# Graph attention on eight cores: another order for TensorE's preparations, another split of the layer norm, and the bias inside the matrix that turns the sums

## The chip, the cores and the metric

The kernel runs on all 8 cores of one Trainium2 chip. Each core computes one graph of the batch, all run the same program on their own data, and none talks to another. The metric is the device time in microseconds (us) of the slowest core; lower is better.

## The reference, cut to what matters

```python
h = jnp.maximum(_layernorm(x, axis=-1), 0.0)          # x: (8, 1500, 64), one graph per core
feats = jnp.einsum('bnf,hfo->bhno', h, kernel)        # 4 heads of 16
f_self = jnp.einsum('bnf,hfd->hbnd', h, attention_kernel)
f_other = jnp.einsum('bnf,hfd->hbdn', h, attention_kernel_2)
masked = a_h * jnp.einsum('hbnd,hbdm->hbnm', f_self, f_other)   # a_h: adjacency, 1500 x 1500
masked = jnp.where(masked >= 0, masked, 0.2 * masked) / jnp.sqrt(jnp.float32(ATT))
attn = softmax(masked + jnp.where(a_h == 0, -1e9, 0.0)) * (a_h != 0)
out = x + jnp.maximum(jnp.einsum('bhnm,bhmo->bhno', attn, feats) + bias, 0)
```

## The kernel before, in words

A core splits its 1500 nodes into 12 tiles of 125 rows, and into 3 chunks of 4 tiles (500 nodes). The main loop has 72 steps: for each of the 3 chunks of target nodes, for each of the 12 source tiles, for each of 2 pairs of heads. A step `i` passes through three engines. TensorE (PE) writes the scores of two heads to one of three slots in PSUM (`first_scores`, L793 with `self_4k`). VectorE (DVE) adds the mask and takes the maximum with zero in place (`relu_mask`, L615). TensorE adds a second product on top (`second_scores`, L793 with `self_k`), and ScalarE (ACT) takes the exponential to `probs` (`exps`, L490). For each source tile TensorE then adds `feats` times `probs` into `acc_ps`, in two halves of the columns (`sum_half`, L833: four heads, each a matmul in float32). The feature block has a column of ones, so that row 16 of each head's 32 rows of `acc_ps` holds the softmax's denominator.

Each engine works through its own queue in the order of the program. PE's queue at iteration `i` is: the second scores of `i`, the first scores of `i+2` (which wait until the exponential of `i-1` has freed the slot), one half sum, and then whatever `PREP_AT` puts there.

What TensorE prepares goes through one bank, `prep_ps`. `hT` is the transposed, normalised input of a chunk (`make_hT`, L739, read by ACT at L464). `proj` are the projections of chunks 1 and 2 (L743); ACT reads them at L467 (`high`) and DVE takes the rest (`low`, L607). `feats` is at L747, read by ACT at L470. `norm` (L759) and `top` (L763) are a check on the size of the numbers, which sets `flag`. `turn` (L772) transposes the sums of a finished chunk. `PREP_AT` says in which iteration each is queued on PE; ACT follows in the same iteration, DVE two later. Chunk 0 is prepared ahead of the loop.

Ahead of the loop the layer norm is done in two groups: the 4 tiles of chunk 0 (`x_loaded[0]`), and the 8 others (`x_loaded[1]`). DVE computes mean, centred values, squares and variance; POOL (GpSimd) raises to the power -0.5 (`rstd`, L367); DVE scales chunk 0 (`norm_scale`, L570), POOL the others. PE multiplies zeros meanwhile (`warm`, L841, L845 and L854).

A finished chunk ends like this (`end`): ACT copies `acc_ps` to `acc_sb` (L503), PE turns it (four transposes), and DVE divides by the denominator; then come bias, maximum with zero and the addition of `x`. For the first two chunks these three are POOL's (`finish`), in the last one DVE's, in two halves.

## Time and profile before

| | us |
|---|---|
| Median of 3 runs of the kernel | 120.39 |
| Lowest and highest of them | 120.35, 121.78 |
| The profiled execution, its own time | 119.6 |
| Its span (slowest core, core 2) | 117.6 |
| Spans of all cores | 117.4 to 117.6 |
| DVE, start of the first `relu_mask` | 13.97 |
| PE, first second scores (step 0) | 15.42 |
| DVE, start of the last `relu_mask` | 108.0 |

The span runs from the first to the last instruction of the slowest core; 2.0 us of the profiled execution's time lie outside it. The profile gives PE as busy in 93% of the span, DVE in 85%, ACT in 69%, POOL in 43%. PE's busy time counts overlapping records once and includes the drain of each matmul, so 93% does not mean that the array works all that time.

### The profile page before, as it was taken

To read this page: it belongs to the slowest core of one execution; us is meant where nothing else is said; L and a number is where in the kernel's file an instruction comes from. 1 tells how busy PE (TensorE), PEld (TensorE's weight loads), DVE (VectorE), ACT (ScalarE), POOL (GpSimd) and SP (SyncE) were. 2 spreads that over 40 slices of the span, in tenths; PEclk is the share of its full clock that TensorE was granted. 3 is DMA by queue.
4 is the path that set the end of the run, shared out by engine and by line. 5 is a ranking of instruction groups with operands and counts; after the bars stand their busy time and mean duration, and the time that the engine had idled before them with its cause. 6 is when DMAs were issued, how large, how long until landed. Compare 5 with 4: busy or idle time off the path is not lost.

```text
span 117.6 us, 2448 instructions; the slowest of 8 cores (117.4 to 117.6 us)
## 1 busy us (share of the span) xinstructions
PE 109.1 (93%) x954; PEld 40.7 (35%) x954; DVE 100.0 (85%) x116; ACT 81.1 (69%) x90; POOL 50.3 (43%) x79
## 2 busy tenths in 40 slices
PE   5999997999999999999999999999999999999920
PEld 2334532225353333334333333333333332333210
DVE  5869998967969999997999999999799997999150
ACT  4014457885868788886878888788688866788620
POOL 6662999347430999898999500000052000000000
PEclk9999999999999999999999999999999999999998
DMA  3899931338679958127000000000000000020002
GB/s 62 185 178 348 365 114 46 90 76 289 202 229 310 297 215 297 60 33 321 0 0 6 0 0 0 6 0 0 0 0 6 0 0 0 6 89 0 3 8 56
DMA packets 4098, 11.45 MB, mean 97 GB/s; under 512 B 690, under 2 KB 2866, under 8 KB 4082
## 3 DMA queue, kind: packets, MB, share of 16 engines
q1 hardware_dynamic: 4082, 11.24, 31.1%
q8 instruction: 9, 0.15, 0.5%
q14 instruction: 7, 0.06, 0.2%
HBM read 9.82 MB, written 0.39 MB: 87 GB/s over the span
## 4 chain that ended last, share of the span: by engine, by line
PE 82%; ACT 6%; DVE 4%; DMA 2%; issue 1%; POOL 1%; ACTq 0%
PE score_ps L793 36%; PE acc_ps L833 33%; PE score_ps L743 3%; ACT probs L490 3%; DMA x_sb<-x 2%; PE prep_ps L743 2%; PE prep_ps L747 2%; ACT acc_sb L503 2%; PE prep_ps L772 1%; PE prep_ps L739 1%; POOL rstd L367 1%; PE prep_ps L759 1%; ACT hT L464 1%; ACT high L467 1%; PE score_ps L854 1%
## 5 line engine op out<-in xcount | busy, mean ns | idle before, releaser
L615 DVE SCALAR_TENSOR_TENSOR score_ps<-score_ps,mask 125x1000 f32<-125x1000 f32 x72 | 84.4, 1206 | 5.0 <-PE score_ps L793 2.4
L490 ACT ACTIVATE probs<-score_ps 125x1000 f32<-125x1000 f32 (+1 forms) x73 | 72.1, 992 | 15.5 <-PE score_ps L793 12.3
L833 PE MATMUL acc_ps<-probs,feats 125*32 125x250 f32 x576 | 45.1, 386 | 0.7 <-ACT acc_sb L503 0.5
L793 PE MATMUL score_ps<-self_k,other_k 64*125 64x500 f16 x144 | 30.5, 421 | 0.0
L793 PE MATMUL score_ps<-self_4k,other_k 64*125 64x500 f16 x144 | 28.9, 398 | 1.0 <-ACT probs L490 0.8
L388 POOL TENSOR_SCALAR mask<-adj_f 125x500 bf16<-125x500 f32 x36 | 21.7, 625 | 9.1 <-DMA adj_f<-adj_t 8.5
L793 PEld LDWEIGHTS score_ps<-self_k,other_k 64*125 64x125 f16 x144 | 9.5, 129 | 27.3 <-issue 14.2
L833 PEld LDWEIGHTS acc_ps<-probs,feats 125*32 125x32 f32 x576 | 11.5, 108 | 18.1 <-issue 17.0
L793 PEld LDWEIGHTS score_ps<-self_4k,other_k 64*125 64x125 f16 x144 | 9.5, 129 | 12.9 <-ACT probs L490 10.1
L427 POOL TENSOR_TENSOR res<-res,bias_bc 125x256 f32<-125x256 f32 x2 | 1.5, 730 | 19.8 <-DVE res L634 19.8
L464 ACT ACTIVATE hT<-prep_ps 64x500 f32<-64x500 f32 x3 | 1.7, 581 | 8.6 <-PE prep_ps L739 8.6
L841 PE MATMUL score_ps<-warm 128*128 128x500 bf16 x14 | 6.0, 622 | 1.2 <-DVE warm L657 1.2
L378 POOL TENSOR_SCALAR self_4k<-self_k 128x1000 f16<-128x1000 f16 x2 | 5.4, 2722 | 3.7 <-DMA self_k<-low 3.6
L411 POOL TENSOR_TENSOR norm_sq<-clipped 128x500 bf16<-128x500 f16 x6 | 6.1, 1021 | 0.5
L367 POOL TENSOR_TENSOR rstd<-var_e,half_neg 125x4 f32<-125x4 f32 x3 | 3.4, 1140 | 3.1 <-DVE var_e L564 3.1
L629 DVE RECIPROCAL rec<-prep_ps 125x16 f32<-125x16 f32 (+1 forms) x3 | 0.7, 241 | 4.1 <-PE prep_ps L772 4.1
L408 POOL TENSOR_SCALAR clipped<-high 128x500 f16<-128x500 f16 x6 | 3.6, 604 | 0.5
L467 ACT ACTIVATE high<-score_ps 128x500 f16<-128x500 f32 x4 | 2.3, 587 | 2.0 <-PE score_ps L743 2.0
L743 PE MATMUL score_ps<-hT,w_scaled 128*128 128x500 f32 x8 | 3.6, 591 | 0.0
L841 PEld LDWEIGHTS score_ps<-warm 128*128 128x128 bf16 x14 | 1.9, 146 | 4.4 <-issue 3.2
L607 DVE TENSOR_TENSOR low<-prep_ps,high 128x500 f16<-128x500 f32 x2 | 1.4, 679 | 1.6 <-ACT high L467 1.6
L503 ACT ACTIVATE acc_sb<-acc_ps,tiny 128x500 f32<-128x500 f32 (+1 forms) x4 | 2.2, 569 | 0.8 <-PE acc_ps L833 0.8
(73 smaller groups left out, 50.7 us busy)
## 6 DMA issues: line engine op xcount, KB each, us to landing
adj_f<-adj_t SPq DMA_DIRECT2D x8, 1000.0 KB, 8.9
adj_f<-adj_t SPq DMA_DIRECT2D x4, 250.0 KB, 6.9
x_sb<-x SPq DMA_DIRECT2D x1, 256.0 KB, 5.0
out<-res SPq DMA_DIRECT2D x2, 128.0 KB, 1.8
other_k<-high SPq DMA_DIRECT2D x4, 62.5 KB, 3.8
other_k<-low SPq DMA_DIRECT2D x4, 62.5 KB, 3.8
self_k<-high SPq DMA_DIRECT2D x4, 62.5 KB, 2.9
self_k<-low SPq DMA_DIRECT2D x4, 62.5 KB, 2.4
```

The source lines that it names most:

```text
L367: nc.gpsimd.tensor_tensor(rstd[:, t], var_e[:, t], half_neg[:, t], ALU.pow).then_inc(ln_g, 1)
L378: nc.gpsimd.tensor_scalar(self_4k[:, k, :, :], self_k[:, k, :, :], 4.0, None, ALU.mult)\
L388: nc.gpsimd.tensor_scalar(mask[:, u, :], adj_f[0:P, g % ADJ_RING, CN * m:CN * m + CN], -1.0, MASK, ALU.add, ALU.mult).then_inc(mask_made, 1)
L408: nc.gpsimd.tensor_scalar(clipped[:, :], high[:, n, :], CLIP, -CLIP, ALU.min, ALU.max)\
L411: nc.gpsimd.tensor_tensor(norm_sq[:, n, :], clipped[:, :], clipped[:, :], ALU.mult)\
L490: nc.scalar.activation(probs[:, i % RING, :, part], score_ps[0:P, i % SLOTS, :, part], ACT.Exp, scale=EXP_SCALE).then_inc(exp_made, 1)
L503: nc.scalar.activation(acc_sb[:, part], acc_ps[:, part], ACT.Identity, bias=tiny[:, :])\
L615: nc.vector.scalar_tensor_tensor(bank, bank, 0.0, mask[:, i // PAIRS, :].unsqueeze(1).to_broadcast([P, 2, CN]), ALU.max, ALU.add).then_inc ...
L743: return mm(bank[:, 0:CN], w_scaled[:, first:first + 128], hT[:, cols(k)], start=True, stop=True)
L793: ins = mm(score_ps[0:P, i % SLOTS, hh, 0:CN], other_k[rows(hh), m // JT, pr, tile(m % JT)], moving[rows(hh), c, pr, :], start=first, stop ...
L833: ins = mm(acc_ps[32 * h:32 * h + OC, part], feats[:, m, h, :], probs[:, (PAIRS * u + pr) % RING, hh, part], start=m == 0 and half == 0, s ...
L841: mm(score_ps[:, SLOTS - 1, 1, 0:CN], warm[:, 0:128], warm[:, :], start=True, stop=True)
```

## The change

It has these parts.

- **Tables.** `PREP_AT` becomes three tables, `PE_AT`, `ACT_AT` and `DVE_AT`. A preparation is now queued on PE ahead of the half sum of its iteration. The projection of chunk 1 and both `feats` are cut in halves, two iterations apart. In nine iterations (`NO_SUM`) there is no half sum, and each is made up for by two in one later iteration (`TWO_SUMS`).
- **Ahead of the loop on PE.** The transposes of chunk 1 move ahead of the early `feats` and of the first scores of step 0; two of the four `warm` matmuls between the first scores of steps 0 and 1 go; the first half of chunk 1's projection stands where the transposes stood.
- **Layer norm.** The mean is no instruction of its own. The 8 later tiles are centred ahead of `norm_scale` instead of behind it. Their squares and sums of squares are eight small ACTIVATEs on ACT, four ahead of the reading of `hT` of chunk 0 and four behind it. `w_scaled` moves from DVE to ACT. `make_tiny` moves from iteration 4 to the front.
- **Ends.** PE no longer transposes: it multiplies by `turner`, a copy of the identity into whose denominator rows SP (SyncE's DMA queue) has written the bias (four DMAs of 16 numbers, and a wait on `turner_made` in front of them). The turned sums then hold sum + bias x denominator. DVE takes the maximum with zero and the product with `rec` in one instruction; one addition of `x` is left.
- **Check.** The six matmuls of `norm` go to four groups of 32 output rows in turn instead of all to the first; `top` has 128 rows instead of 32.

```diff
-PREP_AT = {0: ("proj", 1), 2: ("hT", 2), 4: ("proj", 2), 6: ("feats", 1), 10: ("feats", 2), 60: ("norm",), 63: ("top",)}
-ACT_LAG, DVE_LAG = 0, 2
+PE_AT = {0: ("proj", 1, 1), 1: ("hT", 2), 3: ("proj", 2), 6: ("feats", 1, 0), 8: ("feats", 1, 1),
+         11: ("feats", 2, 0), 13: ("feats", 2, 1), 60: ("norm",), 63: ("top",)}
+ACT_AT = {1: ("hT", 2), 3: ("proj", 2), 8: ("feats", 1), 13: ("feats", 2)}
+DVE_AT = {1: ("proj", 1), 5: ("proj", 2), 62: ("norm",), 65: ("top",)}
+NO_SUM, TWO_SUMS = (3, 6, 8, 11, 13, 26, 50, 60, 69), (5, 9, 12, 15, 17, 28, 52, 62, 70)
...
+            sp.wait_ge(turner_made, 1)
+            for h in range(H):
+                row = OC * h + D
+                sp.dma_start(turner[row:row + 1, OC * h:OC * h + D], bias[:, D * h:D * h + D])\
+                  .then_inc(turner_biased, 16)
...
+            nc.scalar.activation(turner[:, :], ident[:, :], ACT.Copy).then_inc(turner_made, 1)
+            def square_tiles(k):
+                act.wait_ge(centred_made, 4)
+                for t in range(JT * k, JT * k + JT):
+                    nc.scalar.activation(squared[:, t, :], centred[:, t, :], ACT.Square, accum_out=var_s[:, t:t + 1])\
+                      .then_inc(squares, 1)
+            nc.scalar.activation(w_scaled[:, :], w_sb[:, 0:FEATS], ACT.Copy, scale=SCALE).then_inc(w_scaled_made, 1)
+            square_tiles(1)
             read_hT(0)
+            square_tiles(2)
...
+            read_hT(1)
             act.wait_ge(early_made, len(EARLY) + 1)
             act.wait_ge(zero_made, 2)
             read_feats(0, early_feats)
-            read_hT(1)
+            prepare(("proj", 1))
             for i in range(STEPS):
...
-            norm_stats(0)
+            make_tiny()
+            norm_centre(0)
+            first_var()
             norm_eps(0)
-            nc.vector.tensor_scalar(w_scaled[:, :], w_sb[:, 0:FEATS], SCALE, None, ALU.mult).then_inc(const_v, 1)
+            norm_centre(1)
             norm_scale()
-            norm_stats(1)
+            norm_eps(1)
+            norm_eps(2)
...
-                    nc.vector.tensor_tensor(r, o[:, :, :, 0:D], rec[:, t, :].unsqueeze(3).to_broadcast([P, tiles, H, D]),
-                                            ALU.mult).then_inc(out_v, 1)
+                    nc.vector.scalar_tensor_tensor(
+                        r, o[:, :, :, 0:D], 0.0, rec[:, t, :].unsqueeze(3).to_broadcast([P, tiles, H, D]),
+                        ALU.max, ALU.mult).then_inc(out_v, 1)
...
-                    ins = nc.tensor.transpose((turned_late if late else turned)[:, j, :], acc_sb[:, tile(j)], ident[:, :])
+                    ins = mm((turned_late if late else turned)[:, j, :], acc_sb[:, tile(j)], turner[:, :], start=True,
+                             stop=True)
...
+                    group = slice(32 * (n % 4), 32 * (n % 4) + 32)
-                    ins = mm(prep_ps[0:32, 0:CN], ones, norm_sq[:, n, :], start=n == 0, stop=n == SPLITS - 1)
+                    ins = mm(prep_ps[group, 0:CN], ones, norm_sq[:, n, :], start=n < 4, stop=n + 4 >= SPLITS)
...
-                if i >= 2:
-                    sum_half((i - 2) // 2, i % 2)
-                if i in PREP_AT:
-                    prepare(PREP_AT[i])
+                if i in PE_AT:
+                    prepare(PE_AT[i])
+                for _ in range(0 if i < 2 or i in NO_SUM else 2 if i in TWO_SUMS else 1):
+                    sum_half(half // 2, half % 2)
+                    half += 1
```

On DVE, from the first centring to the scaling of chunk 0. Before:

```order
L550 TENSOR_REDUCE sums<-x_sb 125x4
L552 TENSOR_SCALAR mean<-sums 125x4
L554 TENSOR_TENSOR centred<-x_sb,mean 125x256
L557 TENSOR_TENSOR squared<-centred 125x256
L559 TENSOR_REDUCE var_s<-squared 125x4
L564 TENSOR_SCALAR var_e<-var_s 125x4
L664 TENSOR_SCALAR w_scaled<-w_sb 128x640
L570 TENSOR_TENSOR normed<-centred,rstd 125x256
L550 TENSOR_REDUCE sums<-x_sb 125x8
```

And now, with each row's waits (`x_loaded_1` is the load of the 8 later tiles, `ln_g` the power from POOL):

```order
8 L574 TENSOR_REDUCE sums<-x_sb 125x4 [waits x_loaded_0]
9 L576 SCALAR_TENSOR_TENSOR centred<-sums,x_sb 125x256 [waits centred_made]
10 L583 TENSOR_TENSOR squared<-centred 125x256 [waits centred_made]
11 L585 TENSOR_REDUCE var_s<-squared 125x4 [waits ln_v]
12 L593 TENSOR_SCALAR var_e<-var_s 125x4 [waits ln_v]
13 L574 TENSOR_REDUCE sums<-x_sb 125x8 [waits x_loaded_1]
14 L576 SCALAR_TENSOR_TENSOR centred<-sums,x_sb 125x512 [waits centred_made]
15 L599 TENSOR_TENSOR normed<-centred,rstd 125x256 [waits ln_g]
```

The reduction and the centring of the 8 later tiles now stand in front of the scaling that chunk 0 waits for.

On PE, from chunk 0's projections to the second scores of step 1. Before:

```order
4 L743 MATMUL score_ps<-hT,w_scaled 128x500 x4
5 L747 MATMUL score_ps<-w_sb,hT 125x64 x4
6 L793 MATMUL score_ps<-self_4k,other_k 125x500 x2
7 L854 MATMUL score_ps<-warm 128x500 x4
8 L793 MATMUL score_ps<-self_4k,other_k 125x500 x2
9 L739 MATMUL prep_ps<-ident,normed 64x125 x4
10 L793 MATMUL score_ps<-self_k,other_k 125x500 x2
11 L793 MATMUL score_ps<-self_4k,other_k 125x500 x2
12 L743 MATMUL prep_ps<-hT,w_scaled 128x500
```

And now:

```order
4 L769 MATMUL score_ps<-hT,w_scaled 128x500 x4
5 L764 MATMUL prep_ps<-ident,normed 64x125 x4
6 L773 MATMUL score_ps<-w_sb,hT 125x64 x4
7 L830 MATMUL score_ps<-self_4k,other_k 125x500 x2
8 L892 MATMUL score_ps<-warm 128x500 x2
9 L830 MATMUL score_ps<-self_4k,other_k 125x500 x2
10 L769 MATMUL prep_ps<-hT,w_scaled 128x250
11 L830 MATMUL score_ps<-self_k,other_k 125x500 x2
12 L830 MATMUL score_ps<-self_4k,other_k 125x500 x2
13 L769 MATMUL prep_ps<-hT,w_scaled 128x250
```

The transposes moved from behind the first scores of step 1 to ahead of those of step 0, and the projection of chunk 1 is in two pieces.

On PE, at iteration 26, where the first chunk's sums are turned. Before:

```order
92 L793 MATMUL score_ps<-self_4k,other_k 125x500 x2
93 L833 MATMUL acc_ps<-probs,feats 32x250 x4
94 L772 MATMUL prep_ps<-ident,acc_sb 125x128 x4
95 L793 MATMUL score_ps<-self_k,other_k 125x500 x2
96 L793 MATMUL score_ps<-self_4k,other_k 125x500 x2
```

And now, through iteration 28:

```order
90 L830 MATMUL score_ps<-self_4k,other_k 125x500 x2
91 L801 MATMUL prep_ps<-turner,acc_sb 125x128 x4
92 L830 MATMUL score_ps<-self_k,other_k 125x500 x2
93 L830 MATMUL score_ps<-self_4k,other_k 125x500 x2
94 L870 MATMUL acc_ps<-probs,feats 32x250 x4
95 L830 MATMUL score_ps<-self_k,other_k 125x500 x2
96 L830 MATMUL score_ps<-self_4k,other_k 125x500 x2
97 L870 MATMUL acc_ps<-probs,feats 32x250 x8
```

The half sum of iteration 26 moved behind the turning, to iteration 28, and the turning is a matmul in float32 instead of a transpose.

## Rows read from the trace of the kernel before

**Rows 1.** Timeline of PE, two steady steps (start us, us, engine, line, operation)
```profile
38.27 0.42 PE L793 MATMUL score_ps<-self_k,other_k 64*125 64x500 f16 x2
38.53 0.38 PE L793 MATMUL score_ps<-self_4k,other_k 64*125 64x500 f16 x2
38.84 0.63 PE L833 MATMUL acc_ps<-probs,feats 125*32 125x250 f32 x8
39.39 0.42 PE L793 MATMUL score_ps<-self_k,other_k 64*125 64x500 f16 x2
...
40.71 0.43 PE L793 MATMUL score_ps<-self_k,other_k 64*125 64x500 f16 x2
```

**Rows 2.** Timeline of ACT in the same stretch
```profile
38.73 1.00 ACT L490 ACTIVATE probs<-score_ps 125x1000 f32<-125x1000 f32 x1 [0.31 <-PE score_ps L793]
```

**Rows 3.** Timeline of DVE ahead of the loop
```profile
5.33 0.17 DVE L564 TENSOR_SCALAR var_e<-var_s 125x4 f32<-125x4 f32 x1
...
6.95 0.43 DVE L570 TENSOR_TENSOR normed<-centred,rstd 125x256 f32<-125x256 f32 x1 [0.93 <-POOL rstd L367]
7.29 0.68 DVE L550 TENSOR_REDUCE sums<-x_sb 125x8 f32<-125x512 f32 x1
...
8.21 0.69 DVE L554 TENSOR_TENSOR centred<-x_sb,mean 125x512 f32<-125x512 f32 x1
```

**Rows 4.** SP's queue (the second load of x), and x's landings on core 2
```profile
1.86 0.57 SPq L293 DMA_DIRECT2D x_sb<-x  x1
...
DMA to landing us min/median/max: 2.5/3.7/5.0
```

**Rows 5.** x's landings on core 0, which has the shortest
```profile
DMA to landing us min/median/max: 2.1/3.1/4.1
```

**Rows 6.** Timeline of PE ahead of the loop
```profile
1.24 6.01 PE L841 MATMUL score_ps<-warm 128*128 128x500 bf16 x14 [1.24 <-DVE warm L657]
...
7.94 1.01 PE L845 MATMUL score_ps<-warm 128*128 128x500 bf16 x4
8.87 3.59 PE L743 MATMUL score_ps<-hT,w_scaled 128*128 128x500 f32 x8
12.30 0.98 PE L747 MATMUL score_ps<-w_sb,hT 128*125 128x64 f32 x8
13.21 0.43 PE L793 MATMUL score_ps<-self_4k,other_k 64*125 64x500 f16 x2
...
14.87 0.62 PE L739 MATMUL prep_ps<-ident,normed 125*64 125x125 f32 x4
15.42 0.42 PE L793 MATMUL score_ps<-self_k,other_k 64*125 64x500 f16 x2
```

**Rows 7.** Timeline of ACT ahead of the loop and at its first steps
```profile
8.14 0.58 ACT L464 ACTIVATE hT<-prep_ps 64x500 f32<-64x500 f32 x1 [6.07 <-PE prep_ps L739]
9.98 0.59 ACT L467 ACTIVATE high<-score_ps 128x500 f16<-128x500 f32 x1 [1.26 <-PE score_ps L743]
...
13.32 0.38 ACT L470 ACTIVATE feats<-score_ps 125x256 f32<-125x256 f32 x1 [0.23 <-PE score_ps L747]
```

**Rows 8.** Timeline of PE: the second scores of step 19
```profile
43.15 0.42 PE L793 MATMUL score_ps<-self_k,other_k 64*125 64x500 f16 x2
```

**Rows 9.** Timeline of PE: feats of chunk 1, and what follows them
```profile
26.49 1.08 PE L747 MATMUL prep_ps<-w_sb,hT 128*125 128x64 f32 x8
27.50 0.42 PE L793 MATMUL score_ps<-self_k,other_k 64*125 64x500 f16 x2
```

**Rows 10.** Timeline of PE: the first turning, and what follows it
```profile
53.20 0.70 PE L772 MATMUL prep_ps<-ident,acc_sb 128*125 128x128 f32 x4
53.83 0.42 PE L793 MATMUL score_ps<-self_k,other_k 64*125 64x500 f16 x2
```

**Rows 11.** Timeline of PE: the six matmuls of norm, and what follows them
```profile
96.08 1.01 PE L759 MATMUL prep_ps<-norm_sq,head_ones 128*32 128x500 bf16 x4
...
97.45 0.42 PE L793 MATMUL score_ps<-self_k,other_k 64*125 64x500 f16 x2
```

More of the change, by code:

```diff
@@ L95, in gat_program @@
         tiny = sb("tiny", [128, 1], f32)
+        turner = sb("turner", [128, 128], f32)
         half_neg = sb("half_neg", [P, TILES], f32)
@@ L166, in gat_program @@
         ln_v = sem("ln_v")
+        centred_made = sem("centred_made")
+        var_made = sem("var_made")
         ln_g = sem("ln_g")
+        squares = sem("squares")
+        w_scaled_made = sem("w_scaled_made")
         normed_made = sem("normed_made")
@@ L239, in early_bank @@
             return score_ps[:, n // 2, n % 2, :]
-        USES = [("hT", 0), ("hT", 1)]
+        USES = [("hT", 0), ("hT", 1), ("proj", 1)]
         for s in range(STEPS):
-            if s in PREP_AT:
-                USES.append(PREP_AT[s])
+            if s in PE_AT and PE_AT[s][:2] not in USES:
+                USES.append(PE_AT[s][:2])
             if s % CHUNK_STEPS == TURN_LAG and s >= CHUNK_STEPS:
@@ L682, in _ @@
             go = by_flag(dve)
-            for n, part in ((0, 0), (0, 1), (1, 0), (0, 2), (1, 1), (0, 3), (1, 2), (1, 3)):
+            for n, part in ((0, 0), (0, 1), (0, 2), (1, 0), (1, 1), (1, 2)):
                 end(CHUNKS - 1 + n, part)
@@ L740, in make_hT, with make_proj, make_feats @@
                 ins.then_inc(prep_made, 1)
-            def make_proj(k, first, bank):
-                return mm(bank[:, 0:CN], w_scaled[:, first:first + 128], hT[:, cols(k)], start=True, stop=True)
-            def make_feats(k, bank):
-                for j in range(JT):
+            def make_proj(k, first, bank, part=slice(0, CN)):
+                at = slice(CN * k + part.start, CN * k + part.stop)
+                return mm(bank[:, part], w_scaled[:, first:first + 128], hT[:, at], start=True, stop=True)
+            def make_feats(k, bank, tiles=range(JT)):
+                for j in tiles:
                     ins = mm(bank[0:P, H * D * j:H * D * (j + 1)], hT[:, tile(JT * k + j)], w_sb[:, FEATS:],
@@ L776, in prepare @@
             def prepare(use):
-                prep_free(pe, use)
+                part = use[2] if len(use) > 2 else None
+                if not part:
+                    prep_free(pe, use[:2])
                 if use[0] == "hT":
@@ L780, in prepare @@
                 elif use[0] == "proj":
-                    pe.wait_ge(hT_made, use[1] + 1)
-                    make_proj(use[1], PLAIN, prep_ps).then_inc(prep_made, 1)
+                    if not part:
+                        pe.wait_ge(hT_made, use[1] + 1)
+                    ins = make_proj(use[1], PLAIN, prep_ps, slice(0, CN) if part is None else HALVES[part])
+                    if part != 0:
+                        ins.then_inc(prep_made, 1)
                 elif use[0] == "feats":
-                    make_feats(use[1], prep_ps).then_inc(prep_made, 1)
+                    ins = make_feats(use[1], prep_ps, range(2 * part, 2 * part + 2))
+                    if part:
+                        ins.then_inc(prep_made, 1)
                 elif use[0] == "norm":
@@ L850, in _ @@
                 make_proj(0, 128 * (PAIRS * side + pr), early_bank(n)).then_inc(early_made, 1)
+            make_hT(1)
             make_feats(0, early_feats).then_inc(early_made, 1)
             first_scores(0)
-            for n in range(WARM_HT):
+            for n in range(WARM_HT // 2):
                 mm(score_ps[:, SLOTS - 1, 1, 0:CN], warm[:, 0:128], warm[:, :], start=True, stop=True)
             first_scores(1)
-            make_hT(1)
+            prepare(("proj", 1, 0))
+            half = 0
             for i in range(STEPS + 2):
```

91 lines of the change are left out of this document (43 added, 48 removed).

## The prediction

> **What bounds the kernel now.** I read the timeline of the steady part first. Two steps take 40.71 - 38.27 = 2.44 us [rows 1], 1.22 each. The chain runs through two engines: second scores at 38.27; their exponential starts 0.46 later, at 38.73, and takes 1.00 [rows 2]; the first scores that need its slot follow; then a half sum; then the second scores two steps on. PE's own work in a step is 0.26 (second scores, to 38.53) + 0.31 (first scores, to 38.84) + 0.55 (half sum, to 39.39) = 1.12 [rows 1]. So PE has 0.1 us a step to spare, and what is put into its queue beyond that moves everything behind it, one for one. Then I read the front: step 0's second scores start at 15.42 [rows 6]. From there to step 19's, at 43.15 [rows 8], are 27.73 us for 19 steps, against 19 x 1.22 = 23.2 in steady state. The change can win in the 15.4 us before the loop, in these 4.5 us of excess, at the two turnings and at `norm`.
>
> **Ahead of the loop: DVE's queue now waits for the second load of x.** Before, DVE finished chunk 0's variance at 5.33 + 0.17 = 5.50, waited for POOL's power and scaled chunk 0 at 6.95; only then came the 8 later tiles, at 7.29, with no wait in front of them [rows 3]. That load was issued at 1.86 and landed 5.0 us later, at 6.86 [rows 4]; on core 0 the longest landing is 4.1, which makes 5.96 [rows 5]. Now the reduction (0.68) and the centring (0.69) of the 8 tiles stand in front of the scaling, behind that load. With 0.04 us between dependent instructions: 6.86 + 0.04 + 0.68 + 0.03 + 0.69 + 0.04 = 8.34 for the scaling, against 6.95: 1.4 us later. By core 0's landing it is 7.44, 0.5 later. The metric is the slowest core, and I take 1.4. The mean that disappears (some 0.2) saves nothing, since the wait is for the load. `make_tiny` goes into DVE's idle time ahead of the first load of x.
>
> Behind the scaling stands the old chain: the reading of `hT` starts 8.14 - 6.95 = 1.19 later [rows 3, 7]. ACT must by then be through four squares of 64 columns. No row shows one. ACT takes 0.58 for 500 columns and 0.38 for 256 [rows 7], so 0.2 per 244 columns, and about 0.22 for 64; the upper bound is 0.38 each, plus as much again if the summed output costs an instruction. Four make 0.9, 1.5 or 3.0 us, so a delay of 0, 0.3 or 1.8. I take 0.05. The other four squares fit between 8.14 + 0.58 = 8.72 and the first `high` at 9.98 [rows 7], a gap of 1.26; later ones gain 0.25 per `high` back. The Trainium skill, page "ScalarE: Activation LUTs", section "What ACT_TABLE_LOAD costs", gives 186 ns + 0.833 ns per element, with 93 ns overlap back to back: an estimate of 0.24 + 3 x 0.15 = 0.68 for four, with which the sum would be 0.05 less. `w_scaled` on ACT (640 columns, some 0.7 by the same slope) and `turner` lie in ACT's idle time before 8.14.
>
> So the reading of `hT` (call its end T, before 8.72) ends at 8.72 + 1.45 = 10.17.
>
> **From T to step 0.** Four projections start 0.15 behind T and last 12.30 - 8.87 = 3.43 [rows 6]. Then, before: `feats` 0.91 (12.30 to 13.21), first scores, `warm`, first scores, transposes 0.55 (14.87 to 15.42), and second scores at 15.42 = T + 6.69 [rows 6]. Now: transposes end at T + 4.12, `feats` at T + 5.03, so the first scores of step 0 are at T + 5.03 instead of 13.21 = T + 4.49. Two `warm` take 0.47, and first scores that had to wait 0.36, so those of step 1 are at T + 5.86. A preparation costs its records and about 0.17 for the change-over (the turning: 0.63 for four records of 0.11 [rows 10]; `feats`: 1.01 for eight [rows 9]). A half projection is two records of half of 3.43 / 8, 0.21 each [rows 6], so 0.60. Step 0's second scores are then at T + 6.82. That is +0.13. POOL makes `normed` of chunk 1 while the four projections run, so the transposes don't wait for it.
>
> **Steps 0 to 19.** PE's own work before: 19 scores x 0.57 + 17 half sums x 0.56 + projections 2 x 1.02 + transposes 0.55 + `feats` 2 x 1.01 (27.50 - 26.49, [rows 9]) = 24.9; measured 27.73, so PE waited 2.8. Now: 19 x 0.57; 12 steps with sums of 0.56 and 5 joined second halves at 0.47 (an estimate: no change-over); half projection 0.60, transposes 0.55, projection 1.03, four half `feats` of 0.58: 24.4. The waits, walked through the three queues: ACT must read `proj` of chunk 1 ahead of the first exponential. The half projection ends at T + 8.1, the reading at 8.7, the exponential at 9.6, and only then can step 3's first scores go, 1.4 us after PE is free for them. Behind that each first scores that follow a short iteration wait 0.1 to 0.3, for 1.5 in all. That makes 24.4 + 2.9 = 27.3: -0.45. At step 14 the order is 1.1 ahead, but two half sums are still owed, and the iterations 15 and 17 pay them. Bounds: no waits at all, 24.4 (-3.3); every read in front of an exponential late by its own length again (0.6, twice), +0.8.
>
> **The turnings.** The transposes cost 53.83 - 53.20 = 0.63 for four [rows 10]. A float32 matmul is two records where a transpose is one: `feats` has 8 records for 4 products, 1.01 in all [rows 9], and the same weights' width (125). So a turning costs about 4 x 0.11 = 0.44 more, 1.07; the moving side of 128 columns instead of 64 adds at most 4 x 0.05 = 0.2. Two joined half sums save 0.09. +0.35 each, +0.7 for two (bounds 0, if the passes are hidden in the wait for `acc_sb`, and 1.1). DVE's part stays as long; POOL's three additions were under nobody's wait.
>
> **Norm, top, the last steps.** Six matmuls in one column group cost 97.45 - 96.08 = 1.37 [rows 11]. The half sums show what four groups do: eight records of 250 float32 columns in 0.55 [rows 1]. In groups the six make two rounds: 2 x 0.21 + 0.14 = 0.55, -0.8. The reduction to `top` (0.6 on DVE) was behind the six before; now it delays one mask by 0.6, which the two sums of iteration 62 cover. `top` with 128 columns: +0.1. The sum moved from 69 to 70: second scores of 70 sooner, those of 71 0.1 later: 0. In the last end, each turning of two tiles costs 0.2 more, and each half has one dependent instruction (0.3) less; the second half starts behind the first on DVE: +0.06.
>
> **The sum.** +1.4 +0.05 +0.13 -0.45 +0.7 -0.8 +0.1 +0.06 = +1.2. On the profiled execution: 119.6 + 1.2 = 120.8, a span of 118.8. The median of the runs is 0.8 above the profiled time, so 120.39 + 1.2 = **121.6**.
>
> **The rivals.**
> (a) The load lands as on core 0 everywhere: the front costs 0.5 instead of 1.4: 120.7. For it: only core 2 shows 5.0. Against: one of eight late is enough.
> (b) Faster than before: the new order lets PE run without the long wait at step 3. It decides once steps 0 to 19 win more than 1.65 instead of 0.45. With two thirds of the bound of 3.3, the time is 121.6 + 0.45 - 2.2 = 119.9; with all of it, 118.8. Against: the queue on ACT has the reading of `proj` in front of the first exponential, and nothing goes past it.
> (c) PE's clock falls while it waits for `normed`. The zeros end at 1.24 + 6.01 = 7.25 [rows 6], the transposes now start near 8.9: 1.65 us idle. The first 14 `warm` matmuls took 6.01 / 14 = 0.43 each, the later four 1.01 / 4 = 0.25 with their drain [rows 6]: the levels of 1.2 and 2.4 GHz. At the lower one the projections alone take 3.4 more: 125.0. Before, PE had no such gap in its front. The Trainium skill, page "TensorE: Matmul & The Clock Gate", Part 1, says the low clock is the default and activity releases it; by it a fall would cost the same 3.4.
> (d) The squares are slow (1.5 or 3.0 for four): +0.3 to +1.8, so 121.9 to 123.3.
> (e) The turning costs no more than the transposes (the change does not do what its form says): 120.9.
>
> **How the numbers follow.** Forecast 0.45 (121.6, with 121.1 to 122.2 around it); (a) 0.15; (b) 0.15, of which 0.03 under 118.0; (c) 0.06; (d) 0.11; (e) 0.08. The range leaves out (c), the upper half of (d), and the better half of (b): 119.7 to 122.8. A measurement of this kernel can tell about 2%, 2.4 us. Faster by more: 0.04. Slower by more (over 122.8): (c) and half of (d), 0.12. Within: 0.84.
>
> **What the profile would show.** Right: DVE's reduction of 8 tiles starts on the landing of x, and chunk 0's scaling at about 8.3; PE's second scores of step 0 at 17.0; step 3's first scores with a wait of over 1 us on ACT; 27.3 us from step 0 to step 19; turnings of about 1.07; `norm` 0.55. Wrong: scaling at about 7.0, or steps 0 to 19 in under 26.5 us, or a granted clock under 1 in the front. The forecast falls if the first mask starts before 15 us, or if the loop gives back in PE's waits what I have counted as its work.

## The result and the profile after

| | before | after |
|---|---|---|
| median of 12 runs, us | 120.37 (119.65 to 121.78) | 121.60 (121.12 to 122.30) |
| ratio | | 1.0116, 95% interval 1.0094 to 1.0138 |
| profiled execution, us | 119.6 | 121.39 |
| its span, slowest core, us | 117.6 | 119.7 |

The change costs 1.2 us by the two medians, and 1.2% (1.4 us) by the ratio, which counts only executions in which neither half of the chip ran behind the other. The prediction named 121.6, and 121.6 came. That was luck: the eight cores stopped doing the same thing, and the number is made of other terms than the forecast's. The spans of the cores, with the mean clock that TensorE was granted:

```profile
core 0: 119.3 us, clock 0.980
...
core 2: 117.7 us, clock 0.996
...
core 7: 119.7 us, clock 0.983
```

Cores 1, 2, 5 and 6 end at 117.6 to 117.9; before, all eight ended at 117.4 to 117.6. There the change costs 0.2 to 0.5. Cores 0, 3, 4 and 7 end at 119.3 to 119.7, with a mean clock of 0.98. The metric is the slowest core, so these four set the time. The clock row of the page, which shows core 7 in slices of 3 us, says where it was low:

```profile
PEclk9996899999999999999999999999999999999998
```

The first digits under 9, a 6 and an 8, are the stretch from 9 to 15 us: the front. Windows of core 7 (busy time and count of PE, PEld, DVE, ACT, POOL, then the clock, DMA share, GB/s) narrow it down:

```profile
9.80:13.10 3.30, 3.30 (x6) 1.50 (x5) 0.44 (x1) 1.79 (x10) 3.16 (x4) 0.50 0.99 366
13.10:16.00 2.90, 2.90 (x14) 1.60 (x12) 2.32 (x4) 1.82 (x5) 2.75 (x6) 1.00 0.83 301
```

From 9.8 to 13.1 it is 0.50, which is 1.2 of 2.4 GHz, and in 3.3 us, all of them busy, PE has 6 matmul records where core 2 has 10 in the same window. Why PE had been waiting is in DVE's queue. Core 7's timeline there, which answers to [rows 3]:

```profile
5.52 0.17 DVE L593 TENSOR_SCALAR var_e<-var_s 125x4 f32<-125x4 f32 x1
7.06 0.69 DVE L574 TENSOR_REDUCE sums<-x_sb 125x8 f32<-125x512 f32 x1 [1.37 <-DMA x_sb<-x]
7.78 0.69 DVE L576 SCALAR_TENSOR_TENSOR centred<-sums,x_sb 125x512 f32<-125x512 f32 x1
8.39 0.42 DVE L599 TENSOR_TENSOR normed<-centred,rstd 125x256 f32<-125x256 f32 x1
```

And the second load of x on that core, issue and landing, as in [rows 4]:

```profile
L303 SPq DMA_DIRECT2D x_sb<-x x1: 561/561/561, 1.9 to 1.9; - x1
...
DMA to landing us min/median/max: 2.9/4.0/5.2
```

Issued at 1.86, landed 5.2 later, at 7.04; the reduction that waits for it starts at 7.06, and chunk 0's scaling behind it at 8.39 (forecast: "about 8.3"). POOL's power started at 5.78, took 1.03 and was done at 6.81. What this does to PE on core 7:

```profile
1.24 5.61 PE L878 MATMUL score_ps<-warm 128*128 128x500 bf16 x14 [1.24 <-DVE warm L683]
8.96 0.59 PE L764 MATMUL prep_ps<-ident,normed 125*64 125x125 f32 x4 [2.11 <-DVE normed L599]
9.38 1.54 PE L882 MATMUL score_ps<-warm 128*128 128x500 bf16 x4
10.72 4.72 PE L769 MATMUL score_ps<-hT,w_scaled 128*128 128x500 f32 x8
...
18.68 0.42 PE L830 MATMUL score_ps<-self_k,other_k 64*125 64x500 f16 x2
```

The zeros end at 6.85, PE idles for 2.11, does the transposes of chunk 0, and the clock falls during the next zeros: 1.54 where [rows 6] have 1.01, and 4.72 for the projections where they have 3.59. Now the same engine on core 2, whose clock stayed up, with the places that answer to [rows 8], [rows 10] and [rows 11]:

```profile
1.24 4.50 PE L878 MATMUL score_ps<-warm 128*128 128x500 bf16 x14 [1.24 <-DVE warm L683]
8.69 0.59 PE L764 MATMUL prep_ps<-ident,normed 125*64 125x125 f32 x4 [2.95 <-DVE normed L599]
...
10.04 3.59 PE L769 MATMUL score_ps<-hT,w_scaled 128*128 128x500 f32 x8
...
16.73 0.42 PE L830 MATMUL score_ps<-self_k,other_k 64*125 64x500 f16 x2
...
19.56 0.42 PE L830 MATMUL score_ps<-self_4k,other_k 64*125 64x500 f16 x2 [1.22 <-ACT probs L499]
...
43.78 0.42 PE L830 MATMUL score_ps<-self_k,other_k 64*125 64x500 f16 x2
...
53.27 1.14 PE L801 MATMUL prep_ps<-turner,acc_sb 128*125 128x128 f32 x8 [0.23 <-ACT acc_sb L512]
54.34 0.42 PE L830 MATMUL score_ps<-self_k,other_k 64*125 64x500 f16 x2
...
96.77 0.40 PE L786 MATMUL prep_ps<-norm_sq,head_ones 128*32 128x500 bf16 x4
96.99 0.38 PE L786 MATMUL prep_ps<-norm_sq,plain_ones 128*32 128x500 bf16 x2
97.30 0.43 PE L830 MATMUL score_ps<-self_k,other_k 64*125 64x500 f16 x2
```

One thing stands out against a simple story: core 2 idled **longer** than core 7, 2.95 against 2.11 us, and kept its clock.

With the second scores of a step as milestones, the two traces stand like this (us; the forecast is the prediction's terms added up to that step):

| milestone (a number: second scores of that step) | before, core 2 | after, core 2 | moved | forecast | after, core 7 | moved (before: core 7) |
|---|---|---|---|---|---|---|
| scaling of chunk 0 | 6.95 | 8.13 | +1.18 | +1.4 | 8.39 | +1.52 |
| 0 | 15.42 | 16.73 | +1.31 | +1.58 | 18.68 | +3.34 |
| 19 | 43.15 | 43.78 | +0.63 | +1.13 | 45.72 | +2.65 |
| 31 | 58.70 | 59.63 | +0.93 | +1.48 | 61.57 | +2.94 |
| 60 | 94.89 | 96.02 | +1.13 | +1.83 | 97.95 | +3.14 |
| 68 | 106.03 | 106.33 | +0.30 | +1.13 | 108.26 | +2.30 |
| end | 117.56 | 117.74 | +0.18 | +1.2 | 119.66 | +2.23 |

From step 0 on the columns of cores 2 and 7 run in parallel. The whole difference between them, 1.95 us at step 0, is there before the loop begins: 0.26 from a later load of x, and 1.69 in the stretch where core 7 has the lower clock.

### The profile page after: what moved, and what is told of

Its sections match the earlier page's. It is cut to its first block, busy times and chain, and to the rows that moved or that the text cites. A ratio compares the mean times of both kernels' runs of the same rounds, so it can differ in the third digit from the quotient of the medians.

```text
span 119.7 us, 2483 instructions; the slowest of 8 cores (117.6 to 119.7 us)
## 1 busy us (share of the span) xinstructions
PE 109.5 (92%) x966; PEld 43.1 (36%) x966; DVE 98.6 (82%) x110; ACT 83.8 (70%) x108; POOL 46.3 (39%) x75
## 4 chain that ended last, share of the span: by engine, by line
PE 82%; ACT 6%; DMA 4%; DVE 3%; issue 1%; SPq 1%; ACTq 0%
PE score_ps L830 37%; PE acc_ps L870 31%; DMA x_sb<-x 4%; PE score_ps L769 4%; ACT probs L499 3%; PE prep_ps L801 3%; PE prep_ps L773 2%; PE prep_ps L769 2%; ACT acc_sb L512 2%; PE prep_ps L764 1%; PE score_ps L882 1%; ACT high L476 1%; PE score_ps L773 1%; DVE sums L574 1%; DVE centred L576 1%
## 5 line engine op out<-in xcount | busy, mean ns | idle before, releaser
L870 PE MATMUL acc_ps<-probs,feats 125*32 125x250 f32 x576 | 43.4, 384 | 0.2 <-ACT probs L499 0.2
L404 POOL TENSOR_SCALAR mask<-adj_f 125x500 bf16<-125x500 f32 x36 | 21.2, 608 | 7.9 <-DMA adj_f<-adj_t 7.1
L870 PEld LDWEIGHTS acc_ps<-probs,feats 125*32 125x32 f32 x576 | 12.5, 108 | 17.1 <-issue 14.8
L441 POOL TENSOR_TENSOR res<-res,x_sb 125x256 f32<-125x256 f32 x2 | 1.5, 732 | 23.3 <-DVE res L663 23.3
L769 PE MATMUL score_ps<-hT,w_scaled 128*128 128x500 f32 x8 | 4.7, 744 | 0.0
L801 PE MATMUL prep_ps<-turner,acc_sb 128*125 128x128 f32 x20 | 3.0, 288 | 0.9 <-ACT acc_sb L512 0.8
L764 PE MATMUL prep_ps<-ident,normed 125*64 125x125 f32 x12 | 1.8, 272 | 2.1 <-DVE normed L599 2.1
L521 ACT ACTIVATE squared<-centred 125x64 f32<-125x64 f32 x8 | 1.9, 243 | 2.4 <-DVE centred L576 2.4
```

The costliest lines, as they stand in the source:

```text
L404: nc.gpsimd.tensor_scalar(mask[:, u, :], adj_f[0:P, g % ADJ_RING, CN * m:CN * m + CN], -1.0, MASK, ALU.add, ALU.mult).then_inc(mask_made, 1)
L769: return mm(bank[:, part], w_scaled[:, first:first + 128], hT[:, at], start=True, stop=True)
L801: ins = mm((turned_late if late else turned)[:, j, :], acc_sb[:, tile(j)], turner[:, :], start=True, stop=True)
L870: ins = mm(acc_ps[32 * h:32 * h + OC, part], feats[:, m, h, :], probs[:, (PAIRS * u + pr) % RING, hh, part], start=m == 0 and half == 0, s ...
```

## The experiments

Two accounts were open. **Theory C**: PE's idle time in front of chunk 0's transposes costs it its clock (the granted level falls from 2.4 to 1.2 GHz) on some cores, and that is the 1.2 us. The rival, **W**: it is waits and work, as the prediction had summed them.

**1. Fill the gap with zeros.** Six more `warm` matmuls ahead of chunk 0's transposes (`WARM`; `WARM_HT` are the four behind them), nothing else. The ratios from here on are each to the kernel before on the same chip.

```diff
-WARM, WARM_HT = 14, 4
+WARM, WARM_HT = 20, 4
```

> The changed kernel with 20 instead of 14 zero matmuls in front of chunk 0's transposes, so that TensorE idles about 1.3 us less there; nothing else. Theory C (the time is lost because TensorE's clock falls behind that gap in some cores, 1.5 us each, and the slowest core counts): no core, or at most one, has a granted clock near 0.98; the kernel lands at 120.5 to 120.9, a ratio to before of about 1.003. Rival W (the sum on record: the wait for the load, the turnings and so on make the whole +1.2, and the clock is not needed): it stays at 121.6, ratio 1.010 to 1.012.

Measured: 119.72 against 119.63 for the kernel before on the same chip, ratio 1.0002 (0.9985 to 1.0018), where theory C had expected 1.003. The load of x was late here too, with chunk 0's scaling at 7.35 to 8.72. But no core's clock fell in the front, and seven cores span 117.2 to 117.7. Core 6, the one with the latest scaling (8.72), spans 118.5; its PE:

```profile
1.24 6.79 PE L878 MATMUL score_ps<-warm 128*128 128x500 bf16 x20 [1.24 <-DVE warm L683]
9.29 0.59 PE L764 MATMUL prep_ps<-ident,normed 125*64 125x125 f32 x4 [1.25 <-DVE normed L599]
9.71 1.01 PE L882 MATMUL score_ps<-warm 128*128 128x500 bf16 x4
```

Idle 1.25, and the later zeros in 1.01. Six useless matmuls buy the 1.2 us back: theory C. W, which had the ratio at 1.010 to 1.012, is out.

**2. Take the cause away.** Chunk 0's scaling goes ahead of the mean of the late tiles; the squares and the last `norm_eps` move behind what they would now hold up.

```diff
             norm_eps(0)
-            norm_centre(1)
             norm_scale()
+            norm_centre(1)
             norm_eps(1)
-            norm_eps(2)
...
                 relu_mask(i)
+                if i == 0:
+                    norm_eps(2)
...
-            square_tiles(1)
             read_hT(0)
-            square_tiles(2)
+            square_tiles(1)
             for n in range(len(EARLY)):
...
                 read_high(n, early_bank(n))
+            square_tiles(2)
```

> The changed kernel with chunk 0 scaled in front of the reduction and centring of the 8 later tiles again, the eight squares behind the reading of hT (four ahead of the first high, four behind the last), and the last var_e behind the first mask. Both theories expect chunk 0's scaling at 6.8 instead of 8.1. Theory C: TensorE has no long gap, no core's clock falls, and the rest of the change wins 0.9 to 1.1 against before: 119.3 to 119.5, ratio 0.991 to 0.993. Rival W: the front gives back 1.4 of its sum, 120.2, ratio 0.998.

Measured: 118.15 against 119.63, ratio 0.9873 (0.9846 to 0.9900), spans 115.6 to 116.3 on all eight cores, no fallen clock. The scaling starts at 6.09 to 6.60, earlier than in the kernel before (6.81 to 6.95), and now waits for POOL's power and no longer for the second load of x, which lands between 5.7 and 7.0. Core 2's scaling, and its second scores of step 0:

```profile
6.10 0.43 DVE L599 TENSOR_TENSOR normed<-centred,rstd 125x256 f32<-125x256 f32 x1 [1.16 <-POOL rstd L383]
```

```profile
14.76 0.43 PE L831 MATMUL score_ps<-self_k,other_k 64*125 64x500 f16 x2
```

Both theories had it less fast. Three things moved at once here: the scaling, the squares and the last `norm_eps`. From the end of `hT`'s reading to step 0 it takes 6.77 to 6.83, against 6.77 to 6.98 on the cores of the kernel after that kept their clock, so the squares and `norm_eps` are worth 0.2 at most, and the rest is the scaling. This version beats both kernels and is what experiments 4 to 10 start from.

**3. Give the kernel before the same wait.** Only its DVE order changes: mean and centring of the late tiles ahead of chunk 0's scaling.

```diff
@@ norm_stats @@
+                if group:
+                    norm_scale()
                 dve.wait_ge(ln_v, n + 3)
@@ the engine's order @@
-            norm_scale()
             norm_stats(1)
```

> The kernel before with one thing moved: the reduction, the mean and the centring of the 8 later tiles stand in front of the scaling of chunk 0, so that it waits for the second load of x as in the changed kernel. Theory C: scaling at 8.3 to 8.6, 1.4 to 1.6 later, and the clock falls in some cores for another 1.5: 122.9 to 123.6, ratio 1.021 to 1.027, with granted clocks near 0.98 in some cores. Rival W: 121.8, ratio 1.012, all clocks at 0.99 or more.

Measured: 122.19 against 119.63, ratio 1.0214 (1.0188 to 1.0240). The scaling starts at 7.5 to 8.4. Six cores keep their clock and span 117.8 to 118.9; cores 0 and 6 lose it and span 120.1 and 119.8. Core 6:

```profile
1.24 4.93 PE L842 MATMUL score_ps<-warm 128*128 128x500 bf16 x14 [1.24 <-DVE warm L659]
8.47 1.01 PE L740 MATMUL prep_ps<-ident,normed 125*64 125x125 f32 x4 [2.29 <-DVE normed L572]
9.28 1.87 PE L846 MATMUL score_ps<-warm 128*128 128x500 bf16 x4
```

Idle 2.29, transposes 1.01 instead of 0.59, zeros 1.87 instead of 1.01. One wait, put into the old kernel, costs it 2.6 us: 0.4 to 1.5 as delay on the cores that keep their clock, 2.6 and 2.4 on the two that don't. The ratio lies at the lower end of theory C's range (1.021 to 1.027), and W, with 1.012 and no clock under 0.99, is out here too. The other parts of the change, then, gain about what lies between this and the kernel after, 1.0214 - 1.0116, which is 1.2 us.

**4. Turn by transposes again.** In the version of experiment 2 the matrix `turner` is not used, so that the bias is missing from the result.

```diff
-                    ins = mm((turned_late if late else turned)[:, j, :], acc_sb[:, tile(j)], turner[:, :], start=True,
-                             stop=True)
+                    ins = nc.tensor.transpose((turned_late if late else turned)[:, j, :], acc_sb[:, tile(j)], ident[:, :])
```

> The kernel of e2 with the turnings as transposes by the identity again; the bias is left out of the result (nobody adds it). Theory C, by the two kernels' traces: the float32 turning costs 0.44 more each on TensorE, of which 0.1 and 0.2 reached the end in the first two, and 0.2 to 0.3 in the last: 0.4 to 0.6 faster than e2, ratio to before 0.983. Rival W (0.35 each, by the sum on record, and nothing at the end): 0.7 faster, 0.981. A third answer, that the turnings are hidden, would give 0.987.

Measured: 117.00 against 119.97, ratio 0.9770 (0.9721 to 0.9819). Core 2 at the first turning, which stands beside the eight records in 1.14 above:

```profile
51.52 0.70 PE L802 MATMUL prep_ps<-ident,acc_sb 128*125 128x128 f32 x4 [0.23 <-ACT acc_sb L512]
52.15 0.42 PE L830 MATMUL score_ps<-self_k,other_k 64*125 64x500 f16 x2
```

52.15 - 51.52 = 0.63 instead of 1.07. Against experiment 2, with step 0 laid on step 0, the masks run 0.44 earlier from step 31, 0.89 earlier from step 55, and the end is 1.19 earlier: each turning costs its full 0.44, and the last one 0.3. Nothing hides it. Both theories had put it lower (0.4 to 0.7 in all).

**5. Six matmuls of `norm` in one column group**, and `top` with 32 rows.

```diff
-                    group = slice(32 * (n % 4), 32 * (n % 4) + 32)
-                    ins = mm(prep_ps[group, 0:CN], ones, norm_sq[:, n, :], start=n < 4, stop=n + 4 >= SPLITS)
+                    ins = mm(prep_ps[0:32, 0:CN], ones, norm_sq[:, n, :], start=n == 0, stop=n == SPLITS - 1)
```

> The kernel of e2 with the six matmuls of norm all in the first group of 32 rows again, and top with 32 rows. Both theories: norm's stretch on TensorE goes from 0.53 back to 1.37 and the ends move by the same 0.8: ratio to before 0.994. Against both: if the reduction to top on VectorE were what holds the loop there, the difference would be under 0.3, ratio under 0.990.

Measured: 119.00 against 119.97, ratio 0.9936 (0.9908 to 0.9964). Core 2:

```profile
94.94 1.02 PE L786 MATMUL prep_ps<-norm_sq,head_ones 128*32 128x500 bf16 x4
95.80 0.58 PE L786 MATMUL prep_ps<-norm_sq,plain_ones 128*32 128x500 bf16 x2
96.31 0.42 PE L830 MATMUL score_ps<-self_k,other_k 64*125 64x500 f16 x2
```

1.37 instead of 0.53, and the masks are 0.72 to 0.83 later than in experiment 2 from step 65 on. The groups are worth their 0.8, as forecast.

**6. A half sum in every step.**

```diff
-NO_SUM, TWO_SUMS = (3, 6, 8, 11, 13, 26, 50, 60, 69), (5, 9, 12, 15, 17, 28, 52, 62, 70)
+NO_SUM, TWO_SUMS = (), ()
```

> The kernel of e2 with no iteration without a half sum and none with two; preparations still stand ahead of the sum in their iterations. Theory C: what steps 0 to 19 win comes from the halved and moved preparations, and shifting half sums only saves 0.1 for each pair that is joined, nine times, partly: 0.3 to 0.6 slower than e2, ratio 0.990 to 0.992. Rival S: the deferred sums are what keeps ScalarE and VectorE fed, and without them the whole 0.7 of the steps is gone and the turnings cost 0.3 more: 1.0 slower, 0.996.

Measured: 119.25 against 119.97, ratio 0.9946 (0.9923 to 0.9968), so 0.9 slower than with deferred sums by the ratios, and 1.15 from step 0 to the end on core 2. There the second scores of step 0 and of step 19 start here:

```profile
15.16 0.42 PE L831 MATMUL score_ps<-self_k,other_k 64*125 64x500 f16 x2
...
42.78 0.42 PE L831 MATMUL score_ps<-self_k,other_k 64*125 64x500 f16 x2
```

The stretch is 27.62, against 27.04 in experiment 2 and 27.73 in the kernel before. So 0.58 of the 0.69 won in these steps is the deferring of half sums, and 0.11 is left, by difference, for the new order of the preparations. Each turning costs another 0.22 here (the masks are 0.58 late from step 20, 0.80 from 32, 1.02 from 56). The rival was nearer.

**7. `w_scaled` back on DVE**, where it runs beside POOL's power. The power took 1.32 before on core 2 and 1.03 after, with nothing else changed about it.

```diff
@@ ACT @@
-            nc.scalar.activation(w_scaled[:, :], w_sb[:, 0:FEATS], ACT.Copy, scale=SCALE).then_inc(w_scaled_made, 1)
@@ DVE @@
             norm_eps(0)
...
+            nc.vector.tensor_scalar(w_scaled[:, :], w_sb[:, 0:FEATS], SCALE, None, ALU.mult).then_inc(w_scaled_made, 1)
             norm_scale()
```

> The kernel of e2 with w_scaled (128x640) on VectorE again, where the kernel before had it: between var_e and the scaling of chunk 0, while GpSimd raises to the power. Theory P (GpSimd's power is held up by that VectorE instruction): the first power takes 1.32 again instead of 1.02, chunk 0's scaling starts 0.3 later, the end too: ratio to before 0.990. Rival: the power's 1.32 in the kernel before was for another reason (it is the first of its kind), and nothing moves: 0.987.

Measured: 118.34 against 120.00, ratio 0.9868 (0.9835 to 0.9902). The times can't tell this from experiment 2 (0.9873), and the 0.3 us that theory P expected at the end does not show in them. What happens to the power is in the rows. POOL and DVE of core 3:

```profile
5.38 1.36 POOL L383 TENSOR_TENSOR rstd<-var_e,half_neg 125x4 f32<-125x4 f32 x1 [0.71 <-DVE var_e L590]
```

```profile
5.35 0.49 DVE L689 TENSOR_SCALAR w_scaled<-w_sb 128x640 f32<-128x640 f32 x1
6.77 0.43 DVE L596 TENSOR_TENSOR normed<-centred,rstd 125x256 f32<-125x256 f32 x1 [0.93 <-POOL rstd L383]
```

and DVE of core 4, whose power starts at 5.09 and takes 1.03:

```profile
5.45 0.49 DVE L689 TENSOR_SCALAR w_scaled<-w_sb 128x640 f32<-128x640 f32 x1 [0.44 <-DMA w_sb<-w]
```

On the six cores where `w_scaled` starts before the power, the power takes 1.22 to 1.36; on the two where it starts after (cores 2 and 4), 1.03 and 1.04, as on all eight cores of experiment 2. The contention is real, depends on who starts first, and costs the power, and with it the scaling behind it, 0.2 to 0.3. The Trainium skill, page "SBUF — State Buffer", section "Who interferes with whom", names `tensor_scalar` among VectorE's instructions that can hold the ports that it shares with GpSimd, and says that issue order decides who blocks, the other for the whole instruction. The trace agrees: when the power starts, 0.32 to 0.46 of `w_scaled` is still to run, and the delay (0.19 to 0.33) is 0.13 to 0.14 less than that on each of the six cores.

**8. The first exponential ahead of ACT's reading of chunk 1's projection.**

```diff
-ACT_AT = {1: ("hT", 2), 3: ("proj", 2), 8: ("feats", 1), 13: ("feats", 2)}
+ACT_AT = {0: ("proj", 1), 1: ("hT", 2), 3: ("proj", 2), 8: ("feats", 1), 13: ("feats", 2)}
...
             read_feats(0, early_feats)
-            prepare(("proj", 1))
             for i in range(STEPS):
```

> The kernel of e2 with ScalarE's reading of chunk 1's projection behind the exponential of step 0 instead of in front of it. Theory C: step 3's first scores no longer wait 1.5 us, VectorE's low part comes at about the same time as before, and 0.4 to 0.8 of it reach the end: ratio 0.981 to 0.984. Rival R: the transposes of chunk 2 wait for the low part anyway, and the wait only moves there: no change, 0.987.

Measured: 118.17 against 119.97, ratio 0.9842 (0.9808 to 0.9875). The long wait at step 3 is gone, and PE waits elsewhere on core 2:

```profile
16.36 0.42 PE L830 MATMUL score_ps<-self_4k,other_k 64*125 64x500 f16 x2
17.64 0.59 PE L764 MATMUL prep_ps<-ident,normed 125*64 125x125 f32 x4 [0.86 <-DVE low L635]
18.66 0.42 PE L830 MATMUL score_ps<-self_k,other_k 64*125 64x500 f16 x2 [0.43 <-DVE score_ps L643]
```

From step 6 on the masks start at the same times as in experiment 2 (0.01 apart at most), and steps 0 to 19 take the same 27.04. The ratio alone would not decide: it lies at the edge of theory C's 0.981 to 0.984, and its interval holds the rival's 0.987. By the rows the rival is right. The wait at step 3, moved off ACT, comes back behind DVE.

**9. Fewer zeros, no late load.** Does idle time cost the clock by itself, without DVE's wait for x?

```diff
-WARM, WARM_HT = 14, 4
+WARM, WARM_HT = 8, 4
```

> The kernel of e2 with 8 instead of 14 zero matmuls, so that TensorE idles from about 4.7 to 6.4 although nothing waits longer than in e2. Theory C (idling in the front itself costs the clock): in some cores the clock has not risen or has fallen when the projections run, 1.2 to 3.4 us slower in the slowest core: ratio 0.998 to 1.015, granted clocks of 0.98 or less. Rival: the clock fell in the changed kernel for another reason than TensorE's idling, and the time stays: 0.987.

Measured: 120.59 against 120.00, ratio 1.0056 (1.0021 to 1.0091): 2.2 us slower than the same kernel with 14. Core 3:

```profile
1.24 3.52 PE L879 MATMUL score_ps<-warm 128*128 128x500 bf16 x8 [1.24 <-DVE warm L683]
6.73 1.01 PE L765 MATMUL prep_ps<-ident,normed 125*64 125x125 f32 x4 [1.98 <-DVE normed L599]
7.54 1.87 PE L883 MATMUL score_ps<-warm 128*128 128x500 bf16 x4
9.20 5.22 PE L770 MATMUL score_ps<-hT,w_scaled 128*128 128x500 f32 x8
```

Idle 1.98; the transposes take 1.01, the zeros 1.87, the projections 5.22 (3.59 at the upper level). Seven cores have such rows (on core 4 the transposes take 0.67) and span 117.1 to 118.6; only core 5 has 0.59, 1.01 and 3.59, and spans 116.0. The eight early zeros, at 0.44 each, never left the lower level on six of the seven; on core 4 the last two ran faster, and the clock was low again before the next zeros, which took 1.87. Core 5's eight zeros took the same 3.51 us as the slow cores', and its transposes ran at the upper level all the same. Here the load of x delays nobody (scaling at 6.16 to 6.42), and the loss is there without it. That speaks for theory C, but not for all of it: on six cores this is a clock that had not yet risen, not one that fell behind a gap. The granted clock does not show such a stretch:

```profile
core 3: 118.4 us, clock 1.000
```

Core 3 is one of the two slowest, and its mean is 1.000; that PE ran at the lower level shows only in what the same instructions took.

**10. The whole thing with the ends of the kernel before**: experiment 2, with transposes, POOL's and DVE's addition of the bias, and the last end in its old four parts.

```diff
-                    ins = mm((turned_late if late else turned)[:, j, :], acc_sb[:, tile(j)], turner[:, :], start=True,
-                             stop=True)
+                    ins = nc.tensor.transpose((turned_late if late else turned)[:, j, :], acc_sb[:, tile(j)], ident[:, :])
...
+                nc.gpsimd.tensor_tensor(rj, rj, bias_bc[:, :].unsqueeze(1).to_broadcast([P, JT, H * D]), ALU.add)\
+                  .then_inc(biased, 1)
+                pool.wait_ge(biased, n + 1)
+                nc.gpsimd.tensor_scalar(rj, rj, 0.0, None, ALU.max).then_inc(rectified, 1)
```

> The kernel of e2 with the ends of the kernel before, bias and all: transposes by the identity, the bias, the maximum and x as additions behind them (GpSimd's in the first two ends, VectorE's in the last). Theory C, with e4's result: 0.44 less for each of the first two turnings; in the last end the transposes give 0.3, and one more dependent instruction a half takes that back: 0.9 faster than e2, ratio 0.979 to 0.981, the fastest kernel here. Rival (the shorter chain on VectorE at the very end is worth more than the turnings cost there): 0.5 faster, 0.983.

Measured: 117.53 against 120.00, ratio 0.9797 (0.9759 to 0.9835), spans 114.9 to 115.7. It is the fastest version with the bias in the result, 2% under the kernel before. The bias in the matrix is a loss of 0.9 us (ratio 0.9873 of experiment 2 against 0.9797; on core 2 it is 101.15 against 100.32 from step 0 to the end, 0.83). The new order is a gain once its wait is gone. Of the two forecasts for this run, the one built on experiment 4 (0.979 to 0.981) held.

## Why the prediction was right in its number and wrong in its sum

**The step that failed** is the one that left the clock out of the sum: rival (c), "PE's clock falls while it waits for `normed`", had a chance of 0.06 and a price of 3.4, and the sum went by a clock that stays up. The fall is what sets the time, on four cores of eight in the profiled execution; in each of the other eleven runs one to five cores end at 118.5 us or later with a mean clock of at most 0.986, as those four do (no trace of these runs is kept, so that the fall in their fronts is inferred). The prediction had itself called "a granted clock under 1 in the front" a sign of being wrong. It named the mechanism and where the transposes would start (near 8.9; measured 8.53 to 8.96). Three things about it were wrong:

- The gap. The zeros were taken to end at 7.25, as on core 2 before, which left 1.65 idle. They end at 5.69 to 6.85 now, because the clock rises at another moment in each core and each execution, and PE idles for 1.81 to 2.95. Core 0 of the kernel before, whose zeros end at 5.74, already showed this.
- Its chance. It was judged for one core, and the metric takes the worst of eight. A fall that strikes one to five of eight cores in every run reaches the slowest one every time. The argument that "before, PE had no such gap" was false too, since it rested on core 2 alone: core 0 of the kernel before idles from 5.74 to 7.39, for 1.65, and keeps its clock.
- Its price. 3.4 supposed all eight projections at the lower level. On cores 3, 4 and 7 the clock fell behind the transposes, so that the transposes (0.59) and part of the zeros ran at the upper level; on core 0 it fell during them (0.97). It was back at 13.1 on core 7, in the middle of the projections. From the end of `hT`'s reading to step 0's second scores the four cores took 7.93, 8.31, 8.34 and 8.52, the others 6.77 to 6.98: 1.1 to 1.7 more.

**What covered it up** is that the other terms, which the cores with a steady clock show, came out at +0.2 to +0.5 in the span instead of +1.2. Term by term, the steps on core 2 (+0.18 in all):

- The wait for the load: forecast +1.4, measured +1.11 to +1.19 on the four cores whose clock held, +1.05 to +1.52 on the others. The mechanism held on every core, and so rival (a) is out. The landings are 4.75 to 5.18, so core 2's 5.0 was the right one to take; the rest of the difference is that the scaling starts 0.08 before the centring in front of it ends, where the sum had 0.04 behind it.
- The squares: forecast +0.05, measured 0. ACT's rows on core 2 show that 64 columns take 0.24 each, with a second record of 0.19 for the sum that overlaps the next:

```profile
8.24 0.26 ACT L521 ACTIVATE squared<-centred 125x64 f32<-125x64 f32 x1 [2.17 <-DVE centred L576]
8.41 0.19 ACT L521 ACTIVATION_READ_ACCUMULATOR squared<-centred 125x1 f32 x1
...
9.32 0.58 ACT L473 ACTIVATE hT<-prep_ps 64x500 f32<-64x500 f32 x1
...
18.02 0.59 ACT L476 ACTIVATE high<-prep_ps 128x500 f16<-128x500 f32 x1 [2.72 <-PE prep_ps L769]
18.51 1.90 ACT L499 ACTIVATE probs<-score_ps 125x1000 f32<-125x1000 f32 x2
```

  Four are through in 1.0, just before `hT` is there (9.32 = 8.13 + 1.19, as forecast). The prediction's other estimate, 0.68 for four, had the duration of one right (0.24) and an overlap back to back that does not show here: each starts 0.24 behind the last. Rival (d) is out.
- From `hT` to step 0: forecast 6.82, measured 6.77 to 6.98 where the clock held.
- Steps 0 to 19: forecast -0.45, measured -0.68. The step of the waits was right in its place: the reading of the half projection at 18.02, the exponential to 19.5, step 3's first scores at 19.56, idle 1.22. The size was off because the joined half sums give more than their change-over (experiment 6: 0.58 of it). Rival (b) would have needed 1.65, and experiment 8 shows why that was not to be had by order alone.
- The turnings: forecast +0.35 each, measured +0.11 and +0.20. The turning itself is 54.34 - 53.27 = 1.07, to the digit what was forecast, and its 0.44 over the transposes reaches the end in full (experiment 4), so rival (e) is out. What was missed is that the joined half sums beside it save 0.22, not 0.09 (experiment 6). Another +0.19 stood between steps 19 and 26, where nothing had been forecast.
- `norm` and `top` with the steps to 68: forecast -0.7, measured -0.83 (the matmuls 0.53 where 0.55 was forecast). From 68 to the end: forecast +0.06 for the last end, measured -0.12.

Each is within 0.3 of its forecast. But all except the stretch from 19 to 26 err the same way or not at all, and together the forecast was 1.0 too dear; the clock took that and more on the slowest core. The last step of the sum helped as well. It put the median 0.8 above the profiled time, as in the three runs of the kernel before; now it is 0.2 above. In the profiled execution 120.8 was forecast and 121.39 came, with a span of 118.8 forecast and 119.7 measured. Errors of opposite sign made the number, and that they met at 121.6 is luck.

**The change as a whole**, then. Without its wait (experiment 2 against the kernel before, core 2) it gains 0.66 up to step 0 and 0.68 from there to step 19 (0.58 of it the deferred sums), loses 0.50 from 19 to 60, where the two turnings lie, and gains 0.83 with `norm`: 1.65 in all. The matrix with the bias is a loss of 0.9 in this (experiment 10). The swap in DVE's queue, chunk 0's scaling behind a reduction that waits for x, takes away 2.9 us (1.0116 against 0.9873), with the moved squares as at most 0.2 of it. Experiment 1 (1.0002) splits it: 1.4 of clock and 1.5 of delay. The first of these ratios comes from other runs of the kernel before than the two others, and each has an interval of 0.2 to 0.3 us to either side, so the split is good to some tenths.

## What to carry to other kernels

Before moving an instruction ahead of another in one engine's queue, ask what it waits for and not only how long it takes: here two instructions of 0.7 us behind a load cost up to 2.9. When something delays the front of a kernel on several cores, look at TensorE's idle stretch there on every core, not one: the slowest core decides, and one that loses its clock is enough. A number that comes out right says little: compare milestones on several cores with the forecast's running sum before believing it.

## What the runs showed that was not expected

- **The clock falls on some cores and not on others with the same program and nearly the same gap.** Idle stretches of PE in the front and what came of them: after, fallen 1.99 to 2.30 (cores 0, 3, 4, 7), not fallen 1.81 to 2.95 (cores 1, 2, 5, 6); experiment 3, fallen 2.01 and 2.29, not fallen 1.16 to 3.12; experiments 1 and 2 and the kernel before, 1.65 at most, never fallen. Experiment 9 is left out, as its zeros were fewer. The longest gaps are among those that cost nothing, so the length of the gap does not decide it alone. In the kernel after, the four cores that fell had ended their zeros at 6.36 to 6.85, so late had their clock risen; the three with the longest gaps (2.58 to 2.95) had ended them at 5.69 to 5.96, and core 5, at 6.72, had the shortest gap (1.81). So the moment of the gap after the clock's rise seems to count beside its length; no experiment varied it, and what decides stays open. The Trainium skill, page "TensorE: Matmul & The Clock Gate", Part 1, has the low clock as the default that activity releases; experiment 9 agrees, where after 3.5 us of zeros six cores took 1.01 us for transposes that take 0.59.
- **The granted clock can read 1.000 on a core that ran at the lower level.** It shows the level falling, and not that it had not yet risen (experiment 9, core 3).
- **POOL's power on 125x4 takes 1.03, or up to 1.36 if a `tensor_scalar` of DVE started just ahead of it** (experiment 7).
- **ACT's summed output costs a record of 0.19, but no time in the chain**: squares of 64 columns start 0.24 apart.
